# One-hot look-ups of eight tables: 125 partitions, and up to three columns in one compare

## The diff under test

A table of 1,000 rows is laid out as 125 partitions of eight consecutive rows, where it was 128 partitions of seven and 104 rows more, so that the cast and the subtraction of a table are one instruction each (three for the first table). The copy of the spread ids to SBUF (`id_rows`) is gone; the square is taken straight from PSUM. Of the eight tables, numbered k from 0, ScalarE makes one `hot` block for k = 0, 1, 3, 5, 7 and two for k = 2, 4, 6, where both come from one ReLU. VectorE makes the remaining seven or six in compares of up to three blocks: a `tensor_tensor` with the ids in PSUM, repeated for each block, and the row numbers in SBUF, repeated for each sample.

```diff
-    chunks = [w + 1 for w in whole]
+    chunks = [-(-sizes[f] // P) for f in looked]
+    deep = [sizes[f] // n for f, n in zip(looked, chunks)]
...
+    by_scalar = [1 + (k % 2 == 0 and k > 0) for k in range(LOOKUPS)]
+    by_vector = [n - a for n, a in zip(chunks, by_scalar)]
+
+    AT_ONCE = 3
+    groups = []
+    for k, n in enumerate(by_vector):
+        starts = list(range(len(pieces[k]))) if k == 0 else []
+        left = n - len(starts)
+        parts = -(-left // AT_ONCE)
+        starts += [n - left + left * i // parts for i in range(parts)]
+        groups.append(list(zip(starts, starts[1:] + [n])))
...
-            queue.dma_start(table_rows[:, k % ROWS, 0:w, :],
-                            table[0:n, :].rearrange("(p c) d -> p c d", c=w)).then_inc(table_in[k % ROWS], 16)
-            queue.dma_start(table_rows[0:rest[k], k % ROWS, w, :],
-                            table[n:n + rest[k], :]).then_inc(table_in[k % ROWS], 16)
+            w = chunks[k]
+            laid = tables[looked[k]].rearrange("(p c) d -> p c d", c=w)
+            main = deep[k] - deep[k] % 16
+            queue.dma_start(table_rows[0:main, k % ROWS, 0:w, :], laid[0:main]).then_inc(table_in[k % ROWS], 16)
+            queue.dma_start(table_rows[main:deep[k], k % ROWS, 0:w, :],
+                            laid[main:deep[k]]).then_inc(table_in[k % ROWS], 16)
...
-                done = nc.vector.tensor_tensor(lo[:, c0:c1, :], table_rows[:, k % ROWS, c0:c1, :],
-                                               hi[:, c0:c1, :], ALU.subtract)
-                if c1 == whole[k]:
-                    r = rest[k]
-                    done = nc.vector.tensor_tensor(lo[0:r, c1, :], table_rows[0:r, k % ROWS, c1, :],
-                                                   hi[0:r, c1, :], ALU.subtract)
-                done.then_inc(lo_made, 1)
+                r = deep[k]
+                nc.vector.tensor_tensor(table_lo[0:r, k % PARTS, c0:c1, :], table_rows[0:r, k % ROWS, c0:c1, :],
+                                        table_hi[0:r, k % PARTS, c0:c1, :], ALU.subtract).then_inc(lo_made, 1)
...
-                for c in some:
-                    n = sum(chunks[:k]) + c
+                for c0, c1 in some:
+                    n, g, cols = sum(chunks[:k]) + c1 - 1, c1 - c0, batch - since[k]
                     if n >= RING:
                         dve.wait_ge(hot_used, n - RING + 1)
-                    nc.vector.tensor_scalar(hot[:, n % RING, since[k]:], pZ[1][:, k % 2, since[k]:], of[:, c:c + 1], None,
+                    assert n % RING >= g - 1
+                    nc.vector.tensor_tensor(hot[0:r, n % RING + 1 - g:n % RING + 1, since[k]:],
+                                            pZ[1][0:r, k % 2, since[k]:].unsqueeze(1).broadcast_to((r, g, cols)),
+                                            of[0:r, c0:c1].unsqueeze(2).broadcast_to((r, g, cols)),
                                             ALU.is_equal).then_inc(hot_made, 1)
...
-            def keep_ids(k):
-                act.wait_ge(ids_spread, k + 1)
-                nc.scalar.copy(id_rows[:, k % 2, since[k]:], pZ[1][:, k % 2, since[k]:]).then_inc(ids_kept, 1)
-
...
+                r = deep[k]
+                for s, c in enumerate(range(by_vector[k], chunks[k])):
+                    nc.scalar.activation(square[0:r, k % 2, s, since[k]:], pZ[1][0:r, k % 2, since[k]:], ACT.Square,
+                                         bias=minus_row[counts.index(chunks[k])][0:r, c:c + 1]).then_inc(squared, 1)
...
-                nc.scalar.activation(hot[:, n % RING, since[k]:], square[:, since[k]:], ACT.Relu,
-                                     bias=one[:, :], scale=-2.0).then_inc(rest_hot_made, 1)
+                nc.scalar.activation(hot[0:r, n % RING + 1 - a:n % RING + 1, since[k]:], square[0:r, k % 2, 0:a, since[k]:],
+                                     ACT.Relu, bias=one[0:r, :], scale=-2.0).then_inc(rest_hot_made, 1)
```

More of the change, by code:

```diff
@@ L68, in dlrm_tower @@
     assert max(sizes[f] for f in looked) <= 2048
-    whole = [sizes[f] // P for f in looked]
-    rest = [sizes[f] % P for f in looked]
-    assert all(rest)
-    chunks = [w + 1 for w in whole]
+    chunks = [-(-sizes[f] // P) for f in looked]
+    deep = [sizes[f] // n for f, n in zip(looked, chunks)]
+    assert all(sizes[f] == r * n for f, r, n in zip(looked, deep, chunks))
     max_chunks = max(chunks)
-    widths = sorted(set(whole))
+    counts = sorted(set(chunks))
     RING = 8
+    assert max_chunks <= RING
     ROWS = 3
     PARTS = 3
-    pieces = [[(0, 1), (1, w // 2), (w // 2, w)] if k == 0 else [(0, w)] for k, w in enumerate(whole)]
+    pieces = [[(0, 1), (1, w // 2), (w // 2, w)] if k == 0 else [(0, w)] for k, w in enumerate(chunks)]
     def pieces_made(k):
@@ L85, in dlrm_tower, with groups_made @@
     last_chunk = [sum(chunks[:k + 1]) - 1 for k in range(LOOKUPS)]
+    by_scalar = [1 + (k % 2 == 0 and k > 0) for k in range(LOOKUPS)]
[8 more added lines that the diff above has]
+        groups.append(list(zip(starts, starts[1:] + [n])))
+    def groups_made(k):
+        return sum(len(g) for g in groups[:k + 1])
     since = [LATE * P if k == LOOKUPS - 1 else 0 for k in range(LOOKUPS)]
@@ L119, in dlrm_tower @@
         table_lo = sb("table_lo", [P, PARTS, max_chunks, depth], fp32r)
-        row_of = [sb(f"row_of_{w}", [P, w]) for w in widths]
-        minus_row = [sb(f"minus_row_{w}", [P, 1]) for w in widths]
-        square = sb("square", [P, batch])
+        row_of = [sb(f"row_of_{w}", [P, w]) for w in counts]
+        minus_row = [sb(f"minus_row_{w}", [P, w]) for w in counts]
+        square = sb("square", [P, 2, 2, batch])
         one = sb("one", [P, 1])
-        id_rows = sb("id_rows", [P, 2, batch])
         hot = sb("hot", [P, RING, batch], fp32r)
@@ L155, in dlrm_tower @@
         ids_spread = sem("ids_spread")
-        ids_kept = sem("ids_kept")
         hi_made = sem("hi_made")
@@ L286, in load_table @@
                 queue.wait_ge(lo_made, pieces_made(k - ROWS))
-            table, w, n = tables[looked[k]], whole[k], whole[k] * P
-            queue.dma_start(table_rows[:, k % ROWS, 0:w, :],
-                            table[0:n, :].rearrange("(p c) d -> p c d", c=w)).then_inc(table_in[k % ROWS], 16)
-            queue.dma_start(table_rows[0:rest[k], k % ROWS, w, :],
-                            table[n:n + rest[k], :]).then_inc(table_in[k % ROWS], 16)
+            w = chunks[k]
[4 more added lines that the diff above has]
+                            laid[main:deep[k]]).then_inc(table_in[k % ROWS], 16)
         block = ctx.enter_context(nc.Block())
@@ L346, in _ @@
                                     base=0, pattern=[[-1, P]], channel_multiplier=1).then_inc(ident_set, 1)
-            for w, of, minus in zip(widths, row_of, minus_row):
+            for w, of, minus in zip(counts, row_of, minus_row):
                 nc.gpsimd.iota(of[:, :], pattern=[[1, w]], base=0, channel_multiplier=w,
                                allow_small_or_imprecise_dtypes=True).then_inc(row_of_set, 1)
-                nc.gpsimd.iota(minus[:, :], pattern=[[1, 1]], base=-w * P, channel_multiplier=-1,
+                nc.gpsimd.iota(minus[:, :], pattern=[[-1, w]], base=0, channel_multiplier=-w,
                                allow_small_or_imprecise_dtypes=True).then_inc(row_of_set, 1)
@@ L376, in make_lo @@
                 c0, c1 = pieces[k][piece]
-                hi, lo = table_hi[:, k % PARTS], table_lo[:, k % PARTS]
-                done = nc.vector.tensor_tensor(lo[:, c0:c1, :], table_rows[:, k % ROWS, c0:c1, :],
-                                               hi[:, c0:c1, :], ALU.subtract)
-                if c1 == whole[k]:
-                    r = rest[k]
-                    done = nc.vector.tensor_tensor(lo[0:r, c1, :], table_rows[0:r, k % ROWS, c1, :],
-                                                   hi[0:r, c1, :], ALU.subtract)
-                done.then_inc(lo_made, 1)
+                r = deep[k]
+                nc.vector.tensor_tensor(table_lo[0:r, k % PARTS, c0:c1, :], table_rows[0:r, k % ROWS, c0:c1, :],
+                                        table_hi[0:r, k % PARTS, c0:c1, :], ALU.subtract).then_inc(lo_made, 1)
             def make_hot(k, some):
-                dve.wait_ge(ids_kept, k + 1)
+                dve.wait_ge(squared, sum(by_scalar[:k + 1]))
                 if k == 0:
-                    dve.wait_ge(row_of_set, 2 * len(widths))
-                of = row_of[widths.index(whole[k])]
-                for c in some:
-                    n = sum(chunks[:k]) + c
+                    dve.wait_ge(row_of_set, 2 * len(counts))
+                of = row_of[counts.index(chunks[k])]
+                r = deep[k]
+                for c0, c1 in some:
+                    n, g, cols = sum(chunks[:k]) + c1 - 1, c1 - c0, batch - since[k]
                     if n >= RING:
                         dve.wait_ge(hot_used, n - RING + 1)
```

(49 more changed lines are left out.)

## What the kernel has to compute

```python
e = jnp.stack([tbl_0[ids[:, 0]], ..., tbl_25[ids[:, 25]]], axis=1)   # 512 x 26 x 128
combined = jnp.concatenate([e, r_dense_x[:, None, :]], axis=1)
interact = jnp.einsum('bfd,bgd->bfg', combined, combined)
z = interact[:, _TRIU_I, _TRIU_J]                                    # 512 x 351
h = jnp.concatenate([z, r_dense_x], axis=1)
h = jnp.maximum(h @ W_top1 + b_top1, 0.0)                            # 479 x 512
h = jnp.maximum(h @ W_top2 + b_top2, 0.0)                            # 512 x 256
y = h @ W_top3
```

## Where the time went without the edit

| what | value |
|---|---|
| time, median of 3 runs | 124.43 us (124.05 to 125.6) |
| the profiled execution: time, span | 124.4 us, 122.6 us |
| TensorE / VectorE / ScalarE / GpSimd busy | 106.5 / 77.9 / 67.6 / 75.7 us |
| mean granted TensorE clock | 0.986 |
| chain that ended last, by share | gathers of GpSimd (L357) 59%, "issue" 20%, TensorE 11%, DMA 5% |
| 73 gathers, L357 | 74.8 us busy, 21.9 us between them |
| VectorE: 49 compares of 512 samples, L396 | 0.75 us each |
| ScalarE, cast of 128x896, L473 / of 104x128, L475 | 0.95 / 0.30 us |
| ScalarE, copy of ids L465 / square L485 / ReLU L491 | 0.57 / 0.71 / 0.73 us |
| ScalarE, copy of a looked-up table L496 / of a lot of four L502 | 1.13 / 1.17 us |

### Profiler output for the unedited kernel

The page is one execution under the profiler, slowest core; times in us unless marked ns, Lnnn a source line. Parts: engine busy times, 40 slices in busy tenths (PEclk is TensorE's granted clock), DMA queues, the critical chain, the costliest instruction groups (busy, mean ns, idle before and its releaser), DMA issues.

```text
span 122.6 us, 3777 instructions
## 1 busy us (share of the span) xinstructions
PE 106.5 (87%) x1586; PEld 83.2 (68%) x1586; DVE 77.9 (64%) x185; ACT 67.6 (55%) x170; POOL 75.7 (62%) x81
## 2 busy tenths in 40 slices
PE   4879999999999999679999699989489995749993
PEld 4556656555554646579998599877389894629991
DVE  2199999999999999999130892332981321656002
ACT  3395387669599994988033792224880222444221
POOL 2388778888887878787878787777878780000000
PEclk9999999999999999999999999999999999976999
DMA  3975976688756411121212121111212120000000
GB/s 105 323 242 195 390 231 186 164 266 208 230 141 204 166 55 43 48 70 43 70 43 68 44 67 50 54 55 47 66 48 64 51 62 24 5 0 0 5 0 1
DMA packets 7611, 12.66 MB, mean 103 GB/s; under 512 B 2219, under 2 KB 4083, under 8 KB 7595
## 3 DMA queue, kind: packets, MB, share of 16 engines
q1 hardware_dynamic: 4998, 7.13, 18.9%
q0 software_dynamic: 2336, 4.79, 13.5%
q10 hardware_dynamic: 261, 0.51, 1.3%
HBM read 10.70 MB, written 0.00 MB: 87 GB/s over the span
## 4 chain that ended last, share of the span: by engine, by line
POOL 59%; issue 20%; PE 11%; DMA 5%; POOLq 1%; ACT 1%; DVE 1%
POOL rows L357 59%; DMA idx<-in_ids 3%; PE pZ L635 2%; PE pZ L658 2%; DMA rows<-in_tbl,idx 2%; PE pH L679 2%; PE pT L658 1%; PE pH L658 1%; POOLq L104 1%; PE pZ L651 1%; ACT T L502 1%; PE pH L689 1%; PE pH L651 1%; PE pT L689 1%; PE pT L614 0%
## 5 line engine op out<-in xcount | busy, mean ns | idle before, releaser
L357 POOL DMA_INDIRECT rows<-in_tbl,idx x73 | 74.8, 1025 | 24.9 <-issue 21.9
L396 DVE TENSOR_SCALAR hot<-pZ,row_of 128x512 fp32r<-128x512 f32 (+1 forms) x56 | 37.0, 735 | 1.3 <-ACT id_rows L465 1.3
L600 PE MATMUL pZ<-hot,table_hi 128*128 128x512 f32 (+1 forms) x56 | 28.3, 505 | 1.7 <-DVE table_lo L378 0.9
L602 PE MATMUL pZ<-hot,table_lo 128*128 128x512 f32 (+1 forms) x56 | 23.5, 419 | 0.0
L410 DVE COPY Z<-pZ 29x96 f32<-29x96 f32 x64 | 15.9, 249 | 11.6 <-PE pZ L635 10.3
L600 PEld LDWEIGHTS pZ<-hot,table_hi 128*128 128x128 f32 (+1 forms) x56 | 11.3, 201 | 17.0 <-DVE hot L396 12.4
L403 DVE COPY T<-pT 128x256 f32<-128x256 f32 (+3 forms) x15 | 9.7, 713 | 15.1 <-PE pT L614 14.9
L509 ACT COPY Z<-pZ 29x96 f32<-29x96 f32 x64 | 14.8, 231 | 7.6 <-PE pZ L635 6.4
L635 PE MATMUL pZ<-T 128*29 128x28 f32 x1024 | 12.9, 196 | 6.9 <-issue 5.8
L502 ACT COPY T<-pT 128x256 f32<-128x256 f32 (+3 forms) x22 | 13.4, 722 | 8.1 <-PE pT L614 8.1
L635 PEld LDWEIGHTS pZ<-T 128*29 128x29 f32 x1024 | 11.0, 107 | 9.1 <-issue 8.0
(11 more groups left out here) (52 smaller groups left out, 95.8 us busy)
## 6 DMA issues: line engine op xcount, KB each, us to landing
table_rows<-in_tbl SPq DMA_DIRECT2D x7, 448.0 KB
W1z<-zero SPq DMA_DIRECT2D x1, 1536.0 KB, 8.4
rows<-in_tbl,idx POOLq DMA_INDIRECT x73, 2.7
W<-in_W_top SPq DMA_DIRECT2D x1, 512.0 KB
table_rows<-in_tbl ACTq DMA_DIRECT2D x1, 448.0 KB
table_rows<-in_tbl SPq DMA_DIRECT2D x7, 52.0 KB
rows<-in_r_dense_x SPq DMA_DIRECT2D x1, 256.0 KB, 4.7
W1x<-in_W_top SPq DMA_DIRECT2D x1, 256.0 KB
```

What stands on the lines that cost most here:

```text
L357: pool.indirect_dma_start(out=rows[:, t, order.index(f), :], out_offset=None, in_=tables[f], in_offset=bass.IndirectOffsetOnAxis(ap=idx[:, ...
L396: nc.vector.tensor_scalar(hot[:, n % RING, since[k]:], pZ[1][:, k % 2, since[k]:], of[:, c:c + 1], None, ALU.is_equal).then_inc(hot_made, 1)
L600: nc.tensor.matmul(looked_psum(k), table_hi[0:r, k % PARTS, c, :], hot[0:r, n % RING, since[k]:], start=c == 0, stop=False)
L602: nc.tensor.matmul(looked_psum(k), table_lo[0:r, k % PARTS, c, :], hot[0:r, n % RING, since[k]:], start=False, stop=c == whole[k]).then_in ...
```

## Forecast, written ahead of the run

The prediction took GpSimd's gathers, one every 1.25 us, to set the end. Between 3 us less stall at 5.3 us a table and 2 us more at 4.9, it took 1.4 off 124.4: 123.0 us, range 120.3 to 125.8.

## On the chip

The edit cost 4.1% of the run time.

The changed kernel takes 129.90 us (median of 4 runs, 128.88 to 129.95), the kernel before 124.38 us beside it (4 runs). The ratio is 1.041, 95% interval 1.032 to 1.049: slower, by 5.5 us between the medians.

A forecast was written before the change was run, and what follows sets the result against it.

The forecast's parts named there:

- The look-ups end some 3 us earlier, TensorE waits that out, and the time follows the gathers.: Table look-ups were to end some 3 us earlier, TensorE then idling, with GpSimd's gathers still setting the end.
- their own pace (4.9 and 5.3 us a table): Forecast engine time per table in the look-ups: VectorE 4.9 us, ScalarE about 5.3 us, so 5.3 us a table expected.
- The step from the gathers to the time: Gathers were taken to set the end, so 1.4 us off them was taken off the time: 124.4 to 123.0 us.
- ScalarE loses a copy and a cast, and gains a square.: ScalarE loses 0.57 and 0.29 us, gains a second square and wider ReLU every other table: about 5.3 us a table.
- The rate of the new compare.: VectorE's compare of several columns was to cost about 1.73 us for 1,536 elements and about 1.2 us for 1,024.
- The stall of gathers beside the subtraction is what is left of VectorE's period: Gather stall per table: VectorE's period less four gathers (5.00 us), 0.81 us before, 0.3 at 5.3, about 1.1 at 4.9.
- the first case: At 5.3 us a table the gather stall was to be 0.3 us, over six periods 3 us less.
- The strongest way to a longer time is that the new compare stalls gathers.: Compares would stall gathers throughout the look-ups, some ten of 36 slipping: 137 us; thought unlikely, slower by over 2% 0.13.

## Looking back

### Why the prediction was wrong

It forecast 123.0 us (120.3 to 125.8) and the kernel took 129.9. Five steps:

**The look-ups end some 3 us earlier, TensorE waits that out, and the time follows the gathers.** That the gathers set the end was true of the kernel before. What failed first is that the look-ups would end 3 us earlier. That took VectorE and ScalarE at their own pace (4.9 and 5.3 us a table) and never asked when the tables are there. **The main cause of the slowdown (129.9 us where it had been 124.4) is that the tables land late: the new layout loads each with DMAs over 112 and 13 partitions where it had been 128 and 104, and such DMAs move less in the same time.** While the first tables came in, the DMA engines moved 261 GB/s at a share of 1.02, before 332 GB/s at 0.97. Tables 4 and 5 landed 12.0 us after they were asked for, before 9.6 and 9.0; ScalarE waited 8.7 us for tables where it had waited 3.5, and the seventh look-up ended 5.0 us later in place of 3 earlier. Three runs show it. The change with the old layout put back took 0.989 of the time before; the layout alone, without any of the new compares, 1.029; and the change with a fourth buffer, so that each load is asked for a table earlier, 123.5 us. What in the layout does it is known in part: neither the 4,096 bytes of a descriptor nor the distance of the reads explains it (cut to 3,584 bytes 1.032, at the old distance 1.036), while cutting the old layout's DMA of 128 partitions in 112 and 16 (one more DMA a table, and nothing else) cost 2.5 points (0.989 to 1.015) and took the rate from 332 to 279 GB/s. That is about half of the layout's 5.2 points; the other half was not taken apart.

The step from the gathers to the time failed too, and not by the layout. With the old layout put back and the faster compute kept, the look-ups of the profiled execution ended at 47.6 us, before at 47.8, as the tables still had to land (ScalarE waited 3.8 us for them). Its last gather started 3.0 us earlier, at 97.39 us, but TensorE turned the last lot at 102.75 us, before at 102.93, and waited for no gathered row: its own work stood right behind the gathers, so that 3 us off these are not 3 us off the time. The span was 122.5 us, before 122.6.

The sign of this was in the kernel before: ScalarE waited twice for a table, 2.14 and 1.41 us, with only 2.7 us between the cast and the subtraction behind the first of them. A load 2.4 us longer (12.0 against 9.6), asked for 1.7 us later (17.68 against 15.96), was enough to use that up.

**ScalarE loses a copy and a cast, and gains a square.** It missed that this moves the load of ScalarE's function table (1.28 us). The load had run at 1.88 us, while the ids were on their way; now it runs at 6.44 us, when the ids are spread, and the first cast of a table starts 2.85 us after that of the ids where it was 1.40. With a tiny activation put ahead of the waits this came back, and the kernel still took 1.028 of the time before (1.018 to 1.038, with the change at 1.032 to 1.049), so it is the smaller part, if any. The ids themselves landed at 5.45 us, 1.1 us later than before, while the first tables were being loaded. That seems to be of the slower loads too, by one execution each: with the old layout put back the ids took 3.5 us to land, with its DMA of 128 partitions cut in 112 and 16 they took 4.5, in the changed kernel 4.7; but they took 3.6 in the changed kernel with its descriptors cut to 3,584 bytes.

**The rate of the new compare.** Right: 1.73 us was forecast for three columns of 512 and 1.75 measured, 1.2 us for two and 1.21 measured.

**The stall of gathers beside the subtraction is what is left of VectorE's period: 3 us less in all at 5.3 us a table, 2 us more at 4.9, and 1.4 us less was taken.** The sum came out near the first case, the way did not. The whole row of gathers took 93.2 us, 95.8 before, a gain of 2.6 us. But VectorE had no period: its subtractions of whole tables started 4.5 to 8.4 us apart, as it waited for loads. A gather was prolonged when it started while such a subtraction ran: there were six of them, of 1.09 to 1.97 us in place of 0.94, each ending 0.81 or 0.82 us after the subtraction, and one started 0.06 us ahead of a subtraction took 0.94. They lost 3.2 us in all, 5.8 before. How much is lost hangs on where the starts fall, so that the sum came near is partly luck. It bought nothing, as TensorE was late by more.

**The strongest way to a longer time is that the new compare stalls gathers.** It does not: gathers beside it take 0.94 us and start 1.25 us apart. The kernel came out longer by another way, the loads. The Trainium skill, page "SBUF — State Buffer", section "Who interferes with whom", says that a VectorE instruction with two inputs in SBUF contends with one of GpSimd that reads SBUF, and that one with at most one such input, outside certain fast modes, doesn't. The trace agrees with both: 1.67 us for a gather that started during the subtraction, 0.94 us beside the compare.

On top comes TensorE's clock. In the kernel before, 1.00 was granted from the start to 107 us; in the changed one, after TensorE stood idle for half of 30 to 35 us, 0.57 was granted up to 40 us, and matmuls of 512 columns followed each other by 0.43 us in place of 0.23. The clock dipped again to 0.76 from 58 to 65 us, where the eighth table's matmuls of 384 columns came 0.32 us apart eight times in place of 0.18, 1.1 us in all. The old layout with the new compares had that second dip too (0.32 us apart up to 57.7 us), so this dip is not the layout's; its time, 0.989 of that before (0.978 to 1.001), is no gain clear of noise.

Why a DMA over 112 or 120 partitions is slower is not shown by a row, since the trace doesn't tell which engine wrote which partitions. The Trainium skill, page "DMA: Bandwidth & Descriptors", section "The descriptor swizzle", describes that a transfer over 128 partitions is dealt to the 16 engines so that each writes a port of SBUF of its own. The rates agree with a loss of that dealing for other counts (332 and 361 GB/s where the large DMA spans 128 partitions, 217 to 290 where it spans 112 or 120), but collisions at the ports remain argued.

### What to carry to other kernels

A layout that makes the instructions fewer can make the loads slower: keep a large load on all 128 partitions in one DMA where the data allow it, or measure the rate of the load before the compute is rebuilt on it. Ask of each engine that a change speeds up what it will wait for next; a wait that is hidden in the old profile (here 3.5 us for loads) is the first to come out. Where loads are late in a ring of buffers, one more buffer (four in place of three) gave back 6 us without touching the loads. Before a path is shortened, ask what stands right behind it: here 3.0 us off the gathers left the last lot 0.2 us earlier.

### What the runs showed that was not expected

- DMAs over 112 and 13 partitions moved 261 to 290 GB/s in a stretch in which those over 128 and 104 moved 332, at shares of the engines of 0.96 to 1.07; 120 and 5 partitions, which look neater, moved 217.
- ScalarE's first computing instruction was a copy behind one wait and became a square behind two; with that, the load of its function table (1.28 us) went from 1.88 to 6.44 us, behind the wait for the ids. A square behind one wait, put ahead, brought it back to 2.00 us. Whether it is the number of waits no run takes apart.
- A gather is held up by a subtraction with both inputs in SBUF only when it starts while that runs, and then ends 0.81 or 0.82 us after it (six of six in the changed kernel); one started 0.06 us ahead took its usual 0.94 us.
- A compare of VectorE with one input repeated from PSUM and one from SBUF runs at the rate of single ones: 1,536 elements in 1.75 us, 1,024 in 1.21, 512 in 0.69.
